# A recommendation tower: four times less room for gather descriptors, eight and nine places for one-hots, and a new order of splits, evacuations and tail

## What was changed

In START the three low parts of pairs (VectorE) are steps of their own ("pairs lo") between one-hots: two one-hots, the first two low parts, four one-hots, the third low part, where it was four, two parts, four, one part. TensorE's third turn of pairs stands half a lookup earlier. The split of the dense input moves from before the second tile's samples to behind them. ScalarE evacuates the last gram of a round before the second tile of lookup 0. In the last round layer 3 of the chunk before is put behind the last samples and the first two turns of pairs, and goes through gram's bank with semaphores of its own; the last two steps of layer 2 are ordered by output block.

```diff
--- before.py
+++ after.py
@@ -36,7 +36,7 @@
 KD = 2
 DS = KT // KD
 
-RING = 5
+RING = 8
 LATER_RING = RING + 1
 PAIRS = FIELDS * VECS // 2
 
@@ -57,6 +57,8 @@
 assert ONES_AT < PAIR_STEPS[2][1] == P - SLOT - 1
 
 GRAM_Q = 8
+
+DMA_SCRATCH = 4096
 
 
 def dlrm_tower(nc, x_cols, ids, lookup_ids, tables, lookup_tables, w1, w2, b2, w3, y):
@@ -162,6 +164,8 @@
         tr_evac = sem("tr_evac")
         gram_ready = sem("gram_ready")
         gram_evac = sem("gram_evac")
+        late_ready = sem("late_ready")
+        late_done = sem("late_done")
         tower_ready = sem("tower_ready")
         tower_evac = [sem(f"tower_evac{b}") for b in range(2)]
         y_stored = sem("y_stored")
@@ -197,9 +201,12 @@
         looked_up = lambda p, chunk=0: of(chunk, "looked up", [p])
         both = lambda p, ring=LATER_RING: look_up(p, 0, 0, ring) + look_up(p, 1, 0, ring) + looked_up(p)
         pairs, layer1s = of(-1, "pairs", range(N_P)), of(-1, "layer1", range(M1))
+        pairs_his, pairs_los = of(-1, "pairs hi", range(N_P)), of(-1, "pairs lo", range(N_P))
         layer2s, layer3s = of(-1, "layer2", range(M2)), of(-1, "layer3", range(TILES_PER_CHUNK))
-        START = (rows_of(0, 0) + both(2) + rows_of(0, 1) + of(0, "dense vector") + pairs[:2]
-                 + both(3) + pairs[2:] + both(4))
+
+        START = (rows_of(0, 0) + look_up(2, 0) + pairs_los[:2] + look_up(2, 1) + looked_up(2) + rows_of(0, 1)
+                 + of(0, "dense vector") + pairs[:2] + pairs_his[:2] + look_up(3, 0) + pairs[2:] + pairs_his[2:]
+                 + pairs_los[2:] + look_up(3, 1) + looked_up(3) + both(4))
         for r in range(GR):
             START += layer1s[r:r + 1] + grams_of(0, r)
         ROWS = between(rows_of(1, 0) + layer2s[:1] + rows_of(1, 1) + layer2s[1:] + rows_of(1, 2), samples_of(0, 0))
@@ -210,17 +217,17 @@
 
 
                 steps += of(1, "first tile looked up", [r // 2]) if r % 2 else []
-                steps += (of(1, "second tile looked up", [0]) if r == GR - 1 else []) + grams_of(1, r)
-            return steps + layer3s + of(1, "second tile looked up", [1]) + of(0, "dense parts")
-
-        ROUND = START + ROWS + ahead(LATER_RING) + samples_of(0, 1)
+                steps += grams_of(1, r)
+            return steps + of(1, "second tile looked up", [0]) + layer3s + of(1, "second tile looked up", [1])
+
+        ROUND = START + ROWS + ahead(LATER_RING) + samples_of(0, 1) + of(0, "dense parts")
 
         split = lambda first, last: of(0, "split", range(first, last))
-        FILL = (onehots(0, 2) + split(0, 2) + onehots(2, RING) + split(2, 4)
+        FILL = (onehots(0, 2) + split(0, 2) + onehots(2, 5) + split(2, 4) + onehots(5, RING)
                 + both(0, RING) + split(4, 6) + of(0, "dense vector") + of(0, "dense parts") + both(1, RING) + rows_of(0, 0)
                 + split(6, 8) + both(2, RING) + rows_of(0, 1) + split(8, 10) + both(3, RING)
                 + of(0, "weights hi", range(N_P + 3)) + both(4, RING))
-        first_ahead = [step for step in ahead(RING) if step[0] >= 0 and step[1] != "dense parts"]
+        first_ahead = [step for step in ahead(RING) if step[0] >= 0]
         FIRST = (FILL + rows_of(1, 0) + grams_of(0, 0) + grams_of(0, 1) + rows_of(1, 1) + grams_of(0, 2)
                  + grams_of(0, 3) + of(0, "weights lo", range(N_P + 3)) + samples_of(0, 0) + rows_of(1, 2)
                  + first_ahead + samples_of(0, 1))
@@ -242,11 +249,13 @@
         LAST = START + [step for step in ROWS if step not in layer2s] + of(0, "dense parts")
         for r in range(GR):
             LAST += grams_of(1, r) + of(0, "layer1 step", [N_P], [r])
-        LAST += (layer2s + layer3s + late[:ENDS[0]] + own(pairs[:1]) + late[ENDS[0]:ENDS[1]] + own(pairs[1:2])
-                + late[ENDS[1]:]
-                + of(0, "layer1 step", [0], range(2)) + own(pairs[2:]) + of(0, "layer1 step", [0], range(2, M1))
+        LAST += (layer2s + late + own(pairs[:2] + pairs_his[:2] + pairs_los[:2]) + of(-1, "late layer3")
+                + of(0, "layer1 step", [0], range(2)) + own(pairs[2:] + pairs_his[2:] + pairs_los[2:]) + of(0, "layer1 step", [0], range(2, M1))
                 + of(0, "layer1 step", range(1, N_P), range(M1)) + of(0, "layer1 sum", range(M1))
-                + of(0, "layer2 step", range(M1), range(M2)) + of(0, "layer2 sum", range(M2)) + own(layer3s))
+                + of(0, "layer2 step", range(M1 - 2), range(M2)))
+        for m in range(M2):
+            LAST += of(0, "layer2 step", range(M1 - 2, M1), [m])
+        LAST += of(0, "layer2 sum", range(M2)) + own(layer3s)
 
         TR_USE = {tuple(at): n for n, at in enumerate(
             [at for chunk, *at in FIRST if chunk == 0 and at[0] in ("looked up", "rows")])}
@@ -356,6 +365,8 @@
                 load_next_idx(1, i)
                 load_next_dense(i)
 
+            sp.wait_ge(late_done, 1)
+            sp.sem_inc(sp_gate)
             for b in range(2):
                 sp.wait_ge(tower_evac[b], CHUNKS * (USES // 2) + 1)
             sp.dma_start(y_v, y_sb[:]).then_inc(y_stored, 16)
@@ -484,7 +495,8 @@
                 o = tower_bank(i, AT_2 + m)[:, 0:NCOL]
                 for c in range(M1):
                     last = layer2_step(o, c, m)
-                last.then_inc(tower_ready, 1)
+
+                last.then_inc(tower_ready, 2 if i == CHUNKS - 2 and m == M2 - 1 else 1)
 
             def drain_layer1(i, c, m):
                 if m == 0 and c == N_P:
@@ -498,12 +510,21 @@
                     last.then_inc(tower_ready, 1)
 
             def drain_layer2(i, c, m):
-                if m == 0:
+                if m == 0 or c >= M1 - 2:
                     n = AT_1 + c
                     pe.wait_ge(tower_evac[n % 2], USES // 2 * i + n // 2 + 2)
                 last = layer2_step(tower_ps[(AT_2 + m) % 2][:, 0:NCOL], c, m)
                 if c == M1 - 1:
                     last.then_inc(tower_ready, 1)
+
+            def late_layer3(i):
+                tower_evacuated(i, AT_3)
+
+                pe.wait_ge(gram_evac, GRS * CHUNKS + 1)
+                for s, c in product(range(TILES_PER_CHUNK), range(M2)):
+                    last = nc.tensor.matmul(gram_ps[:, s:s + 1], hid2[:, c, s * P:(s + 1) * P], w3_sb[:, c:c + 1],
+                                            start=c == 0, stop=c == M2 - 1)
+                last.then_inc(late_ready, 1)
 
             def layer3(i, s):
                 if s == 0:
@@ -518,7 +539,7 @@
                     last.then_inc(tower_ready, 1)
 
             stages = {"rows": transpose_rows, "gram": gram_products, "pairs": pairs_up,
-                      "layer1": layer1, "layer2": layer2, "layer3": layer3,
+                      "layer1": layer1, "layer2": layer2, "layer3": layer3, "late layer3": late_layer3,
                       "layer1 step": drain_layer1, "layer2 step": drain_layer2}
 
             def take_round(i, chunks, first=False, steps=ROUND):
@@ -607,7 +628,7 @@
                                                ALU.max, ALU.subtract).then_inc(tower_evac[n % 2], 1)
 
             stages = {"split": split_table, "weights lo": split_weights, "samples": samples,
-                      "dense parts": split_dense, "pairs": split_pairs, "layer1": split_layer1,
+                      "dense parts": split_dense, "pairs lo": split_pairs, "layer1": split_layer1,
                       "layer1 sum": lambda i, m: split_layer1(i, m, tr_ps[m // 2][:, m % 2])}
 
             def take_round(i, chunks, first=False, steps=ROUND):
@@ -712,7 +733,14 @@
             def evac_layer2(i, m):
                 n = AT_2 + m
                 act.wait_ge(tower_ready, USES * i + n + 1)
-                relu(hid2[:, m, :], tower_ps[n % 2][:, 0:NCOL], b2_sb[:, m:m + 1]).then_inc(tower_evac[n % 2], 1)
+
+                relu(hid2[:, m, :], tower_ps[n % 2][:, 0:NCOL], b2_sb[:, m:m + 1]).then_inc(
+                    tower_evac[n % 2], 2 if i == CHUNKS - 2 and n % 2 == AT_3 % 2 else 1)
+
+            def evac_late_layer3(i):
+                act.wait_ge(late_ready, 1)
+                copy(y_sb[:, bass.ds(i * TILES_PER_CHUNK, TILES_PER_CHUNK)],
+                     gram_ps[:, 0:TILES_PER_CHUNK]).then_inc(late_done, 1)
 
             def evac_layer3(i, s):
                 if s == TILES_PER_CHUNK - 1:
@@ -723,9 +751,10 @@
             stages = {"split": split_table, "weights hi": split_weights, "looked up": evac_lookup, "rows": evac_rows,
                       "first tile looked up": lambda i, p: evac_tile_lookup(i, p, 0),
                       "second tile looked up": lambda i, p: evac_tile_lookup(i, p, 1),
-                      "dense vector": dense_vector, "dense parts": split_dense, "pairs": split_pairs,
+                      "dense vector": dense_vector, "dense parts": split_dense, "pairs hi": split_pairs,
                       "layer1": evac_layer1, "layer1 sum": lambda i, m: evac_layer1(i, m, tr_ps[m // 2][:, m % 2]),
-                      "layer2": evac_layer2, "layer2 sum": evac_layer2, "layer3": evac_layer3}
```

(5 more changed lines are left out.)

## The program it belongs to

```python
# ids: 2048 samples x 26 fields; tables of 1000 to 125000 rows x 128, f32; r_dense_x: 2048 x 128
e = jnp.stack([tbl_0[ids[:, 0]], ..., tbl_25[ids[:, 25]]], axis=1)        # 2048 x 26 x 128
combined = jnp.concatenate([e, r_dense_x[:, None, :]], axis=1)            # 27 vectors a sample
interact = jnp.einsum('bfd,bgd->bfg', combined, combined)
z = interact[:, TRIU_I, TRIU_J]                                           # 351 pairs a sample
h = jnp.concatenate([z, r_dense_x], axis=1)                               # 2048 x 479
h = jnp.maximum(h @ W_top1 + b_top1, 0.0)                                 # 479 x 512
h = jnp.maximum(h @ W_top2 + b_top2, 0.0)                                 # 512 x 256
y = h @ W_top3                                                            # 256 x 1
```

## The kernel as it stood

| | |
|---|---|
| median of 3 runs | 371.73 us (371.04 to 371.78) |
| profiled execution | 369.4 us, span 367.2 us |
| PE (TensorE) busy | 332.1 us, 90% |
| DVE (VectorE) busy | 278.0 us, 76% |
| ACT (ScalarE) busy | 151.5 us, 41% |
| POOL (GpSimd) busy | 246.6 us, 67%, 256 gathers of 960 ns |
| chain that ended last | PE 79%, POOL 9%, issue 5%, DMA 3% |

### Its profile

The page is one execution under the profiler, slowest core; times in us unless marked ns, Lnnn a source line. Parts: engine busy times, 40 slices in busy tenths (PEclk is TensorE's granted clock), DMA queues, the critical chain, the costliest instruction groups (busy, mean ns, idle before and its releaser), DMA issues.

```text
span 367.2 us, 14248 instructions
## 1 busy us (share of the span) xinstructions
PE 332.1 (90%) x6320; PEld 312.0 (85%) x6320; DVE 278.0 (76%) x676; ACT 151.5 (41%) x271; POOL 246.6 (67%) x263
## 2 busy tenths in 40 slices
PE   0786789799999999989999899989999899999777
PEld 0775778799999899989999899988999899998676
DVE  4999999994789667994789758894779947863341
ACT  3464644335244353524334342623444252434422
POOL 5878777777777777777777777777777777740000
PEclk9999999999999999999999999999999999999989
DMA  6978322332224222432233322432223322210000
GB/s 224 329 218 263 96 56 60 95 83 61 53 67 117 69 53 61 110 82 61 52 79 93 82 56 56 113 84 59 52 58 114 82 61 52 68 43 5 4 1 3
DMA packets 17117, 30.97 MB, mean 84 GB/s; under 512 B 7488, under 2 KB 9152, under 8 KB 17056
## 3 DMA queue, kind: packets, MB, share of 16 engines
q0 software_dynamic: 8192, 16.79, 18.0%
q1 hardware_dynamic: 8864, 13.27, 11.5%
HBM read 30.03 MB, written 0.01 MB: 82 GB/s over the span
## 4 chain that ended last, share of the span: by engine, by line
PE 79%; POOL 9%; issue 5%; DMA 3%; DVE 1%; ACT 1%; POOLq 0%
PE tr_ps L406 36%; PE gram_ps L431 12%; POOL rows L380 9%; PE tower_ps L453 7%; PE tr_ps L417 7%; PE tower_ps L454 6%; PE tower_ps L455 6%; DMA rows<-in_tbl,idx 2%; PE tower_ps L515 2%; PE tower_ps L449 2%; DVE work L589 1%; PE tr_ps L453 1%; PE tr_ps L454 1%; PE tr_ps L455 1%; DMA idx<-in_ids 0%
## 5 line engine op out<-in xcount | busy, mean ns | idle before, releaser
L380 POOL DMA_INDIRECT rows<-in_tbl,idx x256 | 245.8, 960 | 79.6 <-issue 76.5
L572 DVE TENSOR_TENSOR onehot<-ids_bc,row_no 128x1024 fp32r<-128x1024 int16 x138 | 160.9, 1213 | 22.1 <-PE tr_ps L406 18.7
L406 PE MATMUL tr_ps<-onehot,table_hi 128*128 128x256 f32 x552 | 140.0, 292 | 13.9 <-DVE table_lo L541 11.1
L406 PE MATMUL tr_ps<-onehot,table_lo 128*128 128x256 f32 x552 | 134.1, 282 | 0.0
L406 PEld LDWEIGHTS tr_ps<-onehot,table_hi 128*128 128x128 f32 x552 | 105.1, 190 | 16.2 <-issue 11.1
L647 ACT ACTIVATE vecs<-tr_ps 128x512 f32<-128x512 f32 (+2 forms) x94 | 72.2, 770 | 97.2 <-PE tr_ps L406 81.9
L406 PEld LDWEIGHTS tr_ps<-onehot,table_lo 128*128 128x128 f32 x552 | 105.5, 191 | 0.0
L589 DVE STREAM_TRANSPOSE work<-work 128x32 f32<-128x32 f32 x416 | 52.5, 192 | 10.8 <-ACT work L647 10.7
L431 PE MATMUL gram_ps<-vecs 128*26 128x26 f32 x4096 | 56.0, 191 | 4.5 <-ACT work L647 1.9
L431 PEld LDWEIGHTS gram_ps<-vecs 128*26 128x26 f32 x4096 | 45.2, 103 | 17.4 <-ACT work L647 3.0
L647 ACT ACTIVATE work<-gram_ps 128x208 f32<-128x208 f32 x64 | 34.6, 541 | 59.0 <-PE gram_ps L431 59.0
(11 more groups left out here) (60 smaller groups left out, 330.9 us busy)
## 6 DMA issues: line engine op xcount, KB each, us to landing
work<-in_lookup_tbl SPq DMA_DIRECT2D x8, 512.0 KB, 5.6
rows<-in_tbl,idx POOLq DMA_INDIRECT x256
ids_bc<-in_lookup_ids SPq DMA_DIRECT2D x7, 384.0 KB, 4.1
ids_bc<-in_lookup_ids SPq DMA_DIRECT2D x9, 256.0 KB, 7.2
raw_w<-in_lookup_tbl SPq DMA_DIRECT2D x2, 512.0 KB, 6.4
dense_next<-in_x_cols SPq DMA_DIRECT2D x8, 128.0 KB
raw_w<-in_w_rows SPq DMA_DIRECT2D x3, 256.0 KB, 6.3
raw_w<-in_W_top SPq DMA_DIRECT2D x2, 256.0 KB, 3.2
```

The lines of the kernel that those rows point to most:

```text
L380: pool.indirect_dma_start(out=rows[s][:, f, :], out_offset=None, in_=tables[IN_SLOT[f]][:, :], in_offset=bass.IndirectOffsetOnAxis(ap=idx[ ...
L406: last = nc.tensor.matmul(tr_ps[n % 2][:, t, 0:NCOL], part[:, 2 * p + t, d * KD + k, :], place(LP * DS * i + step)[:, k, t, :], start=firs ...
L572: nc.vector.tensor_tensor(place(count).rearrange("p k t n -> p k (t n)"), ids_bc[:, 2 * p:2 * p + 2, :].rearrange("p t n -> p (t n)").unsq ...
```

## Expected

From the second round TensorE was taken to bound the kernel, with one wait of about 1 us a round. The terms -4.8 + 0.7 + 0.5 - 2.2 = -5.8 us gave 366.0 us, range 362.5 to 369.5.

## Timing with the edit

New time over old: 1.0092, so slower.

The changed kernel takes 374.73 us (median of 4, 374.57 to 375.47) against 371.38 us before: ratio 1.0092, 95% interval 1.0048 to 1.0136. It is slower by about 3.4 us. The profiled execution took 374.64 us with a span of 372.4 us. The profiled execution of before, at 369.4 us, was one of the quicker ones of that kernel, so the two spans differ by more (5.2 us) than the medians (3.4 us).

A forecast was written before the change was run, and what follows sets the result against it.

The forecast's parts named there:

- The hole of about 1 us a round at layer 1 closes, -4.8 us: Steady rounds: with two one-hots fewer ahead, the third low part of pairs is ready before TensorE comes; -4.8 us.
- The deeper ring gives nothing in the rounds: Steady rounds: no lookup waits for a one-hot, so more ring places gain nothing there.
- 0.5 us in the first round after the filling: First round after the filling: VectorE, the full engine, has one one-hot more ahead of the third low part; +0.5 us.
- 0.7 us for the later evacuation of lookup 0: Rounds: evacuating lookup 0 later delays the next turn of rows by 0.1 to 0.2 us a round; +0.7 us.
- -2.2 us in the tail: Tail: layer 3 of the chunk before and a low part leave the chain, layer 2 ends by block; -2.2 us.
- Gathers with less room, the rival at 385 us: Gathers: less descriptor room makes each of 256 wait 0.1 us, 26 us less slack and gain; about 385 us; slower: 0.09.

## Looking back

### Why the prediction was wrong

The prediction was 366.0 us, and faster; the measured time is 374.73 us, 0.9% slower than before. The kernel works through the samples in rounds of 42 us, one for each chunk. The pairs of each sample and the inputs of each layer are split into a high part, which ScalarE makes, and a low part, which VectorE makes from it; between these VectorE makes the one-hot matrices that TensorE uses to look rows up in small tables, some places of a ring ahead. The main cause is the place of the first two low parts of pairs in VectorE's order. The change moved them from behind four one-hots to behind two. VectorE takes its steps in order, and at that point ScalarE has not made the high parts: it must first evacuate a lookup and a unit of rows. VectorE stands still for 2.0 us in every round, has ten more one-hots to make, and reaches the low parts of layer 1 late. TensorE waits there 6.6 us and at the turn of pairs 1.3 us over five rounds, more than the 4.8 us that were removed. Rounds went from 41.98 to 42.66 us.

Two pairs of runs that differ in this one step show it. With rings of 5 and 6 places the kernel took 372.63 us with the low parts behind two one-hots and 365.89 us behind four, and a round 42.66 and 41.49 us. With rings of 8 and 9 places, and the next chunk's ids loaded ahead of the dense input, it took 373.86 and 367.99 us, and a round 42.67 and 41.47 us. Against the kernel before, the change with this step put right and the shorter ring has a ratio of 0.985: a gain of some 5 us, near the one that was forecast.

Point by point:

- **The hole of about 1 us a round at layer 1 closes, -4.8 us.** Right by itself: the third low part of pairs now comes before TensorE does, and that wait is gone from the trace. The step that failed is that nothing is given back for it. The prediction counted one-hots ahead of the third low part and did not ask when the inputs of the first two are there. In the trace before, their high parts were made from 153.76 us on, 2.4 us after VectorE was done with the samples at 151.4, and two one-hots take 2.3 us: no slack would be left. And VectorE comes to its one-hots earlier than before, 3.3 us behind the start of the round's first turn of rows instead of 4.7 us, since it no longer waits for the dense split (1.2 us) ahead of the samples. Together it comes to the low parts 3.6 us earlier, while the high parts come when they did.
- **The deeper ring gives nothing in the rounds.** It held: with the longer ring and the 4 KB alone the round was 41.89 us. But it makes the order brittle. With nine places and the low parts behind four one-hots the kernel took 379.88 us, because the fourth is the next chunk's and its ids were asked for only after the dense split. With the ids asked for first it took 367.99 us.
- **0.5 us in the first round after the filling, for one more one-hot ahead of the third part.** Mis-sized: the filling itself costs, and the prediction had no term for it. The longer ring and the 4 KB alone cost 0.75% (2.8 us of 371); with the changed order the longer ring took 374.73 against 372.63 us, and with the low parts and the ids in good places 0.9954 of the kernel before against 0.9848. That is 2 to 4 us. In the trace three more one-hots stand ahead of the splits of the tables, TensorE waits 4.8 us for the low parts of tables 4 and 5 and 2.8 us for those of tables 8 and 9, and runs for some microseconds at half its clock. How much of the 2 to 4 us is these waits is not shown: with the shorter ring they are gone, yet in the two profiled executions with the shorter ring TensorE came out of a wait for gathered rows at half its clock instead, and the first turn of a second tile's rows behind the filling came at 91.45 and 91.25 us, hardly earlier than in those with the longer ring (90.71 to 91.69 us; 87.73 us before).
- **0.7 us for the later evacuation of lookup 0.** Not seen: TensorE waits for it 0.3 us in five rounds. What ScalarE's new order and the moved split of the dense input do alone was not run.
- **-2.2 us in the tail.** The gain was 3.1 us from the last piece of gram to the end. Layer 3 and the low part did leave the chain; an estimated 0.8 us of the gain is that the profiled execution of the kernel before ran a part of its tail at a granted clock of 0.66 to 0.77, which the prediction did not count.
- **Gathers with less room, the rival at 385 us.** It fell: with 4 KB for their descriptors the gathers take 959 to 962 ns (960 before) and the gaps are the same. The Trainium skill, "SBUF — State Buffer", section "SBUF size: 192, 224, or 256?", books 16 KiB of each partition for these descriptors; the runs here gathered as fast with 4 KiB.

By the prediction's own terms: the rounds were to save 3.6 us with the first round's 0.5 and cost 3.4 us (5 x 0.68); the filling was to be free and costs 2 to 4 us; the tail was to save 2.2 and saved 3.1 us. A further 1.0 us went between the last of these rounds and the tail. That makes 3 to 5 us more, against the 3.4 us between the medians and the 5.2 us between the two profiled executions.

In the filling the clock is part of the bill. After a hole of 4.8 us TensorE's granted clock was 0.50 and a lookup of 32 products took 6.27 us, where one at full clock takes 3.74. The Trainium skill, "TensorE: Matmul & The Clock Gate", section "HAM oscillation — how this bites in real kernels", describes the same: a wait for data lets the clock fall, and the work behind it starts cold. The trace agrees behind this hole; behind the one of 2.8 us the work began at full clock and lost it 1.2 us later.

### What to carry to other kernels

When a step is moved forward in the order of an in-order engine, ask not only who waits for its output but when its inputs are there; a step that comes 2 us before its input stops everything behind it, and the bill comes at another line (here the low parts of layer 1). A longer ring moves an engine further ahead of its consumer, so it also moves forward the moment at which it needs the next chunk's inputs, and in the filling it puts more of the ring's work ahead of work that is more urgent. After such a change look for the loads whose triggers have moved.

### What was not expected of the hardware

TensorE's clock fell after holes of very different length. In the trace of the kernel before, a wait of 3.01 us for gathered rows at 31.3 us left the granted clock at 1.00; in the changed kernel with the ring back at 5 and 6 places, whose filling has the same order, the same wait took 3.12 us and the clock went to 0.59 and 0.50 in the two stretches of 3 us. First the stretch of the kernel before, then the two of that run (busy us of PE, PEld, DVE, ACT, POOL, then the granted clock, DMA share, GB/s):

```profile
30.00:33.00 3.00, 1.69 (x15) 1.69 (x16) 3.00 (x4) 0.56 (x1) 2.08 (x4) 1.00 0.72 214
```

```profile
30.00:33.00 3.00, 1.46 (x7) 1.46 (x8) 3.00 (x4) 0.00 (x0) 2.13 (x3) 0.59 0.86 247
33.00:36.00 3.00, 3.00 (x16) 3.00 (x15) 2.46 (x3) 2.45 (x3) 2.34 (x3) 0.50 0.91 258
```

In the steady rounds, with nine places, the low parts behind four one-hots and the ids loaded late, a hole of 2.24 us was followed by granted clocks of 0.84 and 0.82 over 10 us; in the kernel before, one of 2.28 us at 68.65 us was followed by a clock of 1.00. Equal executions of the kernel before spread from 368.64 to 372.89 us, and the granted clock goes with it: of its 28 runs beside the experiments the seven with a mean clock of 0.990 or more took 368.64 to 370.62 us, the seven with 0.982 or less 370.89 to 372.89 us. Where in the kernel the slower ones lost their clock no run shows, since only one execution of it was profiled.
